# One shared feed-forward block moved into the experts' tail block, and the first stage's order rebuilt

### Which function is being tuned?

```python
# conditioner: v = x, n = 32 tokens of a sequence
q_emb = relu(cond @ W3 + b3)
h = relu(((n * x + sum over tokens of x) * q_emb) @ W2 + b2)
# routing: 64 adapters in F=8 groups of K=8, top 6 kept
scores = softmax(h @ gate_weight.T);  w_dense = scores where in the top 6, else 0
flat = w_dense[:, inv_mapping]                  # (T, 8, 8)
scalar = flat.sum(-1)                           # (T, 8)
soft = softmax(where(flat == 0, -1e9, flat), axis=-1)
# each expert f, I = 176 inner channels, w = soft[:, f]
fused(x, W, qa, qb, scale, w) = x @ W.T + scale * mix_k(w_k * qb_k(qa_k(x)))
xe = h + w @ muW.T
out_f = fused(silu(fused(xe, gate)) * fused(xe, up), down)
# shared block, 352 inner channels
sh = silu(h @ sh_gate.T) * (h @ sh_up.T) @ sh_down.T
return x + sum_f scalar_f * out_f + sh
```

### What does the change do?

One block of the shared feed-forward (8 x 16 = 128 of 352 channels) is taken out of the first stage; each of the 8 experts' tail blocks carries 16 of them in the columns 48 to 63 and 112 to 127, whose weights are fetched by three small transfers per expert, and the tail's scale leaves those rows unscaled. The scaling of the tail goes from GpSimd to VectorE and touches 48 rows. The conditioner's product is taken of `x * q` alone; VectorE adds the sum over the tokens and the bias in PSUM. `h` is computed two chunks ahead. The group softmax takes no maximum. The chunk loop is written out and its parts reordered: the group work of a chunk is done during the next one.

```diff
+FOLD = KR - TAIL
 CW = KR + TAIL
+CF = 2 * KR
+KEPT = ISH - F * FOLD
-SB = [(0, ISH - 2 * P), (ISH - 2 * P, P), (ISH - P, P)]
+SB = [(0, KEPT - P), (KEPT - P, P), (KEPT, P)]
+NB = 2
...
+            def load_fold(e):
+                sp.wait_ge(split_in, e * 16 + 16)
+                e = real(e)
+                up = boot[:, BSG:BSD].rearrange("p (k b g m) -> p k b g m", k=KH, b=NB + 1, g=2)
+                gaps = raw[:, 0:KH * XW].rearrange("p (k m) -> p k m", k=KH)[:, :, XC:XC + CF]
+                gaps = gaps.rearrange("p k (g m) -> p k g m", g=2)[:, :, :, TAIL:KR]
+                for k in range(KH):
+                    sp.dma_start(gaps[:, k], up[:, k, NB, :, bass.ds(e * FOLD, FOLD)]).then_inc(raw_in, 16)
+                sp.dma_start(raw[CW:CF, DN + H:DN + 2 * H],
+                             boot[bass.ds(e * FOLD, FOLD), BSD + NB * H:BOOT]).then_inc(raw_in, 16)
...
# TensorE, first stage
-            def phase1(c, first, last):
-                pe.wait_ge(h_hi, c + 1)
-                pe.wait_ge(h_lo, c + 1)
+            def phase1(c):
                 shared_up(c, 0)
-                if not first:
+                if c == 0:
+                    h_products(1)
+                if c >= 2:
+                    groups_to_rows(c - 2)
+                if c >= 1:
+                    shared_down(c - 1, 1)
+                logits(c)
+                if c >= 1:
+                    weights_to_rows(c - 1)
+                    if c + 2 < NCH:
+                        h_products(c + 2)
...
                     gather(c - 1)
-                    shared_down(c - 1, 2)
...
                 shared_up(c, 1)
-                if last:
-                    pe.wait_ge(hf_ok, NCH)
-                    g_products(0, pA)
-                else:
-                    h_products(c + 1)
-                shared_up(c, 2)
                 shared_down(c, 0)
-                if not first and not last:
-                    groups_to_rows(c - 1)
-                shared_down(c, 1)
...
# TensorE, second stage
-                product(pC[0:CW, :], from_h(n, XC, CW), last=False)
+                product(pC, from_h(n, XC, CF), last=False)
...
-                r = slice(0, CW)
+                r = slice(0, CF)
...
# ScalarE
             def h_high(c):
-                act.wait_ge(h_hi, c)
-                act.wait_ge(h_lo, c)
-                for m in range(KH):
-                    act.wait_ge(h_mm, c * KH + m + 1)
-                    last = act.activation(hf[:, m, :], PS[:, m, :], ACT.Relu, bias=b2s[:, m:m + 1])
-                last.then_inc(hf_ok, 1)
-                act.wait_ge(hf_ok, c + 1)
-                copy(hs[:, 0, :, bass.ds(c * CH, CH)], hf).then_inc(h_hi, 1)
+                act.wait_ge(t_ok, c + 1)
+                act.activation(hs[:, 0, :, bass.ds(c * CH, CH)], PS[:, 0:KH, :], ACT.Relu).then_inc(h_hi, 1)
...
+            def phase1(c):
+                shared_silu(c, 0)
+                logit_rows(c)
+                if c == 0:
+                    h_high(1)
+                if c >= 2:
+                    group_rows(c - 2)
+                logits_copy(c)
+                shared_high(c, 0)
+                if c >= 1:
+                    routed_rows(c - 1)
+                if c >= 2:
+                    group_rows_high(c - 2)
+                if c == NCH - 1:
+                    g_high(0, pA)
+                logits_exp(c)
+                if c >= 1:
+                    groups_exp(c - 1)
+                load_silu()
+                shared_silu(c, 1)
+                if 1 <= c < NCH - 2:
+                    h_high(c + 2)
+                shared_high(c, 1)
...
# VectorE
+            def h_sums(c):
+                dve.wait_ge(h_mm, c + 1)
+                dve.tensor_reduce(vs.rearrange("p (k b) -> p k b", k=KH),
+                                  PS[:, 0:KH, :].rearrange("p k (b s) -> p k b s", s=SEQ), AX, ALU.add).then_inc(sum_ok, 1)
+                dve.wait_ge(sum_ok, c + 1)
+                v = vs.rearrange("p (k b) -> p k b", k=KH)
+                dve.tensor_tensor(v, v, b2s.unsqueeze(2).broadcast_to([P, KH, CB]), ALU.add).then_inc(bias_ok, 1)
+
+            def h_total(c):
+                dve.wait_ge(bias_ok, c + 1)
+                t = PS[:, 0:KH, :].rearrange("p k (b s) -> p (k b) s", s=SEQ)
+                dve.scalar_tensor_tensor(t, t, float(SEQ), vs.unsqueeze(2).broadcast_to([P, KH * CB, SEQ]),
+                                         ALU.mult, ALU.add).then_inc(t_ok, 1)
+
+            def h_low(c):
+                dve.wait_ge(h_hi, c + 1)
+                cols = bass.ds(c * CH, CH)
+                dve.scalar_tensor_tensor(hs[:, 1, :, cols], PS[:, 0:KH, :], 0.0, f32(hs[:, 0, :, cols]),
+                                         ALU.max, sub).then_inc(h_lo, 1)
...
+            def groups(c):
+                flat = PS[:, bank_of(c), TT * E:2 * TT * E].rearrange("p (j e) -> p j e", j=TT)
+                dve.wait_ge(z_exp, c + 1)
+                dve.scalar_tensor_tensor(z, flat, 0.0, z, ALU.not_equal, ALU.mult).then_inc(z_ok, 1)
+                dve.wait_ge(z_ok, c + 1)
+                dve.wait_ge(soft_ok, c)
+                dve.tensor_reduce(gs, z.rearrange("p j (f k) -> p (j f) k", k=K), AX, ALU.add).then_inc(gs_ok, 1)
...
+                dve.reciprocal(gs, gs).then_inc(gr_ok, 1)
...
+            def phase1(c):
...
+                if c < NCH - 1:
+                    h_low(c + 1)
+                weights(c - 1)
+                shared_mul(c, 0)
+                shared_add(c - 1)
+                select(c)
+                group_totals(c - 1)
+                if c + 2 < NCH:
+                    h_sums(c + 2)
+                    h_total(c + 2)
...
+                groups(c - 1)
+                shared_mul(c, 1)
...
                 with when(dve, t, (16,), more):
                     n = cur
+                    dve.wait_ge(scl_in[n.p], n.same * 16 + 16)
+                    dve.wait_ge(silC[n.p], n.now)
+                    dve.tensor_tensor(sC[OWN, :], sC[OWN, :], scl[n.p][OWN, :], ALU.mult).then_inc(scC[n.p], 1)
                     dve.wait_ge(scC[n.p], n.now)
...
# GpSimd
+            def x_times_q(c):
+                pool.wait_ge(x_in, c * 16 + 16)
+                pool.wait_ge(q_ok, 1)
+                pool.wait_ge(h_mm, c)
+                xs = y[:, :, bass.ds(c * CH, CH)].rearrange("p k (b s) -> p k b s", s=SEQ)
+                qc = q[:, :, bass.ds(c * CB, CB)].unsqueeze(3).broadcast_to([P, KH, CB, SEQ])
+                pool.tensor_tensor(xq.rearrange("p k (b s) -> p k b s", s=SEQ), xs, qc, ALU.mult).then_inc(xq_ok, 1)
...
                 with when(pool, t, (16,), more):
-                    pool.wait_ge(scl_in[cur.p], cur.same * 16 + 16)
-                    pool.wait_ge(silC[cur.p], cur.now)
-                    pool.tensor_tensor(sC, sC, scl[cur.p], ALU.mult).then_inc(scC[cur.p], 1)
...
+                    pool.wait_ge(scl_in[cur.p], cur.same * 16 + 16)
                     pool.wait_ge(silA[cur.p], cur.now)
                     pool.tensor_tensor(sA, sA, scl[cur.p], ALU.mult).then_inc(scA[cur.p], 1)
```

More of the change, by code:

```diff
@@ L61 @@
 BW2, BSG, BSD = 0, KH * H, KH * H + KH * SGW
-RSG, RSD = 0, KH * SGW
+SGK = NB * 2 * P
+RSG, RSD = 0, KH * SGK
 BOOT = BSD + 3 * H
 CONSTS = P + 3
-NEG = -1.0e9
+TINY = 1.0e-30
 GONE = -3.0e38
@@ L223, in real, with bank_of @@
             return nc.s_assert_within(e, 0, F - 1, skip_runtime_bounds_check_because="left out in the last pair")
[L225 to L230, removed]
+        def bank_of(c):
+            return 3 if c == NCH - 1 else 2
         block = ctx.enter_context(nc.Block())
@@ L263, in _ @@
             load_rest(0)
-            with sp.Fori(3, NCH) as c:
+            with sp.Fori(3, 6) as c:
+                load_x(c)
+            load_fold(0)
+            with sp.Fori(6, NCH) as c:
                 load_x(c)
@@ L288, in next_rest, with load_unit @@
                 load_rest(e)
-            with sp.Fori(0, NCH - 2) as c:
+            with sp.Fori(0, NCH - 3) as c:
                 store(c)
-            next_split(1)
-            next_rest(1)
-            def load_unit(n):
+            def load_unit(n, fold=None, more=None):
                 e = real(n.e)
@@ L307, in load_unit @@
                              ).then_inc(wexp_in[n.p], 16)
+                if fold is not None:
+                    with sp.If(more):
+                        load_fold(fold)
                 sp.wait_ge(gB_mm[n.p], n.same)
@@ L339, in _ @@
                 with when(sp, t, (15, 16), more):
-                    load_unit(nxt)
+                    if t in (8, 16):
+                        load_unit(nxt, cur.e + 1, more)
+                    else:
+                        load_unit(nxt)
                     load_gate_rows(nxt)
@@ L367, in _, with h_products @@
             mm.then_inc(q_mm, 1)
[L369 to L373, removed]
+            def h_products(c, halves=None):
+                pe.wait_ge(xq_ok, c + 1)
+                pe.wait_ge(h_lo, c)
                 for m in range(KH):
```

(167 more changed lines are left out.)

337 lines of the change are left out of this document (121 added, 216 removed).

### Where does the old version spend its time?

How to read it: one execution, slowest core, us unless ns; L and a number is a source line. 1 busy time by engine, 2 the same in 40 slices (tenths; PEclk the granted TensorE clock), 3 DMA queues, 4 the chain that set the end, 5 groups by cost and what they waited for, 6 DMA issues and landing times.

```text
span 930.7 us, 14672 instructions
## 1 busy us (share of the span) xinstructions
PE 889.2 (96%) x3716; PEld 679.3 (73%) x3716; DVE 723.9 (78%) x1016; ACT 582.6 (63%) x930; POOL 377.8 (41%) x318
## 2 busy tenths in 40 slices
PE   5999999799999999999999999999999999999996
PEld 2666776567777777777777777777777777777774
DVE  4699987578877887788778877887788778877784
ACT  3566565576666666666666666666666666666663
POOL 3556564344434443444344424342444244422221
PEclk9999999999999999999999999999999999999999
DMA  6300110532242224222422242224222422222233
GB/s 218 107 24 23 30 40 23 164 86 72 71 137 66 73 70 138 65 73 71 137 66 71 70 137 67 71 70 137 67 71 70 137 68 70 72 67 70 74 97 145
DMA packets 39791, 78.77 MB, mean 85 GB/s; under 512 B 4640, under 2 KB 6048, under 8 KB 39776
## 3 DMA queue, kind: packets, MB, share of 16 engines
q1 hardware_dynamic: 36608, 68.87, 24.6%
q10 hardware_dynamic: 3168, 9.73, 2.9%
HBM read 70.06 MB, written 8.52 MB: 84 GB/s over the span
## 4 chain that ended last, share of the span: by engine, by line
PE 74%; DVE 14%; ACT 4%; issue 4%; SPq 1%; DMA 1%; POOL 1%; DVEq 1%; ACTq 0%; POOLq 0%
PE ps L357 72%; ACT arena_r L570 2%; ACT arena_f L570 2%; DVE arena_f L848 2%; DVE arena_r L945 1%; DVE arena_f L994 1%; DVE arena_f L1003 1%; DVE arena_f L975 1%; DVE arena_f L972 1%; DVE arena_r L1005 1%; DVE arena_r L947 1%; DVE y L857 1%; DVE arena_f L839 1%; DVE arena_f L916 1%; PE ps L450 1%
## 5 line engine op out<-in xcount | busy, mean ns | idle before, releaser
L570 ACT ACTIVATE arena_r<-arena_f 64x512 fp32r<-64x512 f32 (+3 forms) x480 | 301.7, 630 | 186.5 <-DVE arena_f L994 97.9
L357 PE MATMUL ps<-h_split,arena_r 128*128 (+3 forms) x1056 | 277.6, 402 | 2.4 <-DVE h_split L811 2.4
L1121 POOL TENSOR_TENSOR arena_f<-arena_f 128x512 f32<-128x512 f32 x64 | 82.5, 1290 | 393.4 <-ACT arena_f L701 393.4
L357 PEld LDWEIGHTS ps<-h_split,arena_r 128*128 128x128 f32 (+1 forms) x1056 | 197.1, 188 | 55.4 <-issue 7.9
L357 PE MATMUL ps<-arena_r 128*128 128x512 f32 (+5 forms) x784 | 204.3, 397 | 2.1 <-DVE arena_r L977 1.7
L357 PE MATMUL ps<-h_split,W_even 128*128 (+3 forms) x768 | 202.2, 399 | 0.3 <-DVE a_packed L862 0.3
L357 PEld LDWEIGHTS ps<-arena_r 128*128 128x128 f32 (+5 forms) x784 | 144.5, 186 | 38.9 <-DVE arena_r L977 2.1
L357 PEld LDWEIGHTS ps<-h_split,W_even 128*128 128x128 f32 (+1 forms) x768 | 142.7, 186 | 38.1 <-issue 2.3
L357 PE MATMUL ps<-arena_r,W_even 128*128 128x512 f32 (+4 forms) x640 | 165.5, 395 | 3.3 <-DMA arena_r<-packed_scratch 3.3
L357 PEld LDWEIGHTS ps<-arena_r,W_even 128*128 128x128 f32 (+4 forms) x640 | 118.7, 186 | 34.5 <-issue 3.8
L1125 POOL TENSOR_TENSOR arena_f<-arena_f 128x512 f32<-128x512 f32 x64 | 112.9, 1765 | 41.6 <-ACT arena_f L744 41.6
(11 more groups left out here) (95 smaller groups left out, 867.9 us busy)
## 6 DMA issues: line engine op xcount, KB each, us to landing
arena_f<-soft_scratch SPq DMA_DIRECT2D x128, 256.0 KB, 3.4
arena_r<-packed_scratch SPq DMA_DIRECT2D x192, 48.0 KB
arena_f<-soft_scratch SPq DMA_DIRECT2D x64, 128.0 KB
raw<-in_raw ACTq DMA_DIRECT2D x6, 996.0 KB, 4.7
y<-in_xT SPq DMA_DIRECT2D x8, 512.0 KB, 4.0
out_T<-y SPq DMA_DIRECT2D x8, 512.0 KB, 3.6
packed_scratch<-arena_r SPq DMA_DIRECT2D x24, 128.0 KB
scales<-in_scale ACTq DMA_DIRECT2D x6, 368.0 KB, 5.3
```

What stands on the lines that cost most here:

```text
L357: mm = pe.matmul(out, lhsT, rhs, start=first and n == 0, stop=last and n == len(parts) - 1)
L570: return act.activation(out, in_, ACT.Copy)
L1121: pool.tensor_tensor(sC, sC, scl[cur.p], ALU.mult).then_inc(scC[cur.p], 1)
```

### What were the times without the change?

| | before |
|---|---|
| median of 3 runs | 934.15 us |
| profiled execution: its own time / its span | 932.51 us / 930.7 us |
| granted TensorE clock, mean | 0.992 |
| busy TensorE / VectorE / ScalarE / GpSimd | 889.2 / 723.9 / 582.6 / 377.8 us |

### Did it help?

Change in run time: -2.9%.

The kernel after the change takes 905.98 us (median of 4 runs, 904.97 to 908.17; before 934.1): a ratio of 0.9706, 95% interval 0.9688 to 0.9724. Its profiled execution took 908.17 us, with a span of 906.4 us.

The account below looks back on a forecast made before the run. The prediction took TensorE to set the pace where the change acts. It summed 934 - 38 (dropped products) + 7 (waits) = 903 us, with nothing for start, hand-over or second stage, and forecast 904 us, 8 times in 10 between 894 and 917.

Parts of the forecast that it names:

- the pace: First stage: TensorE, busy 18.99 of 20 us against VectorE's 17.39, was taken to set the time of a chunk.
- The ceiling of 8 x 4.7 = 38 us: First stage: most the change could save, 18 of 54 products or 4.7 us dropped from each chunk.
- VectorE's 12 us a chunk: First stage: VectorE's work per chunk after the change, against about 13.5 us for TensorE.
- The forecast wait of 0.9 us a chunk: First stage: next up product waits for a SiLU and a VectorE product behind the group work, 7 us in all.
- no net change: Start and hand-over to the second stage: claimed to add or save nothing overall.
- should cost nothing there: Second stage: products keep their number and 512 columns with the moved channels in empty tail columns, so no added time.
- The strongest way to the other side: Second stage: added VectorE scaling pass costs 64 x 0.7 = 45 us, total about 941 us; slower given 0.04.
- the small weight transfers, which the forecast put at nothing: Second stage: transfers following each expert's load were said to have a whole unit to land.
- -31 us forecast for the first stage: First stage: 38 us saved by dropped products, less 7 us of added waits.
- 0 for the second stage: Second stage: no time gained or lost in the sum, with TensorE busy for 287 of 290 us.

### Why was the prediction right in its sum and wrong in its terms?

The forecast was 904 us (894 to 917); 905.98 us was measured. The terms came out otherwise, and the errors nearly cancelled: that the sum was right to 2 us is luck.

**What bounds the first stage.** The prediction read TensorE's 19 busy us of 20 as the pace, and so made the removed products worth their own time. That step failed. The chunk was at the same time a closed ring of about 18.8 us (each piece waits for the one before, and the last starts the next turn), in which VectorE worked 11.2 us in one piece between two transpositions of the logits, and the removed products are not on that ring. With the products removed and nothing else changed the kernel took 942.3 us, 1.1% longer than before: TensorE only waited longer (3.24 us a chunk instead of 0.95) and its clock, as the mean of a stretch of 20 us, fell from 1.00 to 0.91. With the order rebuilt and the products left in it took 931.1 us, a ratio of 0.9995, and TensorE's own work filled an 18.7 us chunk. **The main cause of the gain is that the change does both at once**: its new order takes the top 6, the weights, the add to y and part of the group work off the ring (VectorE's part falls from 11.2 to 5 us), and its move takes 18 products away from TensorE. Only together do they bring the chunk from 18.83 to 15.10 us; chunks 2 to 6 give 20.5 us. How the ring's part divides among the reordered pieces is read from the trace and was not tested piece by piece.

**The size of a product.** The ceiling of 8 x 4.7 = 38 us took the busy time of a record, 0.263 us. Twelve up products follow each other in 2.84 us, 0.237 us each, so 18 of them are 4.3 us and the ceiling 34 us. VectorE's 12 us a chunk was near: 16.66 busy us of 20 are 12.6 us of 15.10. The forecast wait of 0.9 us a chunk for VectorE's product of gate and up is there: 0.95 us.

**Start and hand-over: "no net change".** In the profiled runs these stretches grew by 9.0 us: +1.9 us to the first up product, +5.7 us in chunks 0 and 1, +1.4 us in the hand-over; and the forecast had counted chunks 0 and 1 among the eight that get shorter. Some 3.4 us of it is work that only moved: with `h` taken two chunks ahead, eight products of `h` more fall into chunks 0 and 1, and chunk 6 has none. The rest shows as waits and clock. TensorE waits 4.5 us (2.4 before) for `h` of chunk 0, whose sums and bias VectorE now adds behind the product, and then three times 2.8 to 3.0 us in chunks 0 and 1; products behind these waits ran at half clock. Part of this was shown: with products that nobody reads in those waits the clock stayed at 1.00 and the kernel took 900.5 us (ratio 0.9659, against 0.9706). Another part is a VectorE pass over 128 x 4 values that took 4.23 us beside GpSimd's passes; with that pass on ScalarE chunk 0 was 5.1 us shorter in the profile, in part because the clock fell less far, but the measured ratio (0.9696) can't be told from the change's.

**The second stage: "should cost nothing there".** It gained 10.2 us. The strongest way to the other side, at 941 us, VectorE's added pass of 0.7 us on the path of every unit, had the sign wrong: the pass was added, but with GpSimd's scaling gone another VectorE pass fell from 1.78 to 0.69 us, so that VectorE's last low part, which TensorE waits for in every unit, is ready 0.4 us earlier. With the scaling put back on GpSimd the kernel took 917.1 us: 46 units away from the switches of experts took 11.31 instead of 11.15 us each (7.4 us), and the seven at a switch 2.7 us more (from one unit's start to the next). A second change of VectorE's order, which the forecast didn't name, makes the low rows of the next expert's weights behind that last low part and not ahead of it; with only these made early again the kernel took 918.7 us, and nearly all of it lies in the seven units at a switch (12.70 instead of 11.16 us, 10.8 us). Each alone costs as much as the whole gain. The two don't add up to twice the gain, because at a switch they overlap (12.38 us in the kernel before, which has both), and because the seven units behind a switch got 4.7 us longer in all with the change. Why they did was not tested; the small weight transfers, which the forecast put at nothing, are issued about there, and behind the first switch TensorE waited 1.6 us for packed weights.

So -31 us forecast for the first stage was -14 us with its start and hand-over, and 0 for the second stage was -10 us; the rest of the measured 28 us is that the profiled execution after lies 2.2 us above its kernel's median and the one before 1.6 us below.

### What carries over to other kernels?

A busy share of 95% doesn't prove that an engine sets the pace: follow the chain of work through one whole turn of the loop, and ask whether the work to be removed lies on it; if it doesn't, removing it yields waits. Where two limits are nearly equal, a change that removes only one of them shows nothing, and both parts have to be put in before either is judged. When a pass moves between VectorE and GpSimd, look up what ran beside it at its old place: its neighbours' times change too. A wait too short to be listed can still cost: 0.16 us in each of 46 units was 7.4 us here.

### What did the runs show of the hardware?

A VectorE pass can be held up by GpSimd for many times its own length: in the kernel after a pass of the same kind over 128 x 32 values takes 0.18 us (L932), and one over 128 x 4 took 4.23 us. That negation of the maxima (128 x 4) in the kernel after, and GpSimd's passes beside it (start, us):

```profile
33.86 4.23 DVE L895 TENSOR_SCALAR arena_f<-arena_f 128x4 f32<-128x4 f32 x1
38.03 0.07 DVE L896 MEMSET arena_f<- 128x8 f32 x1
```

```profile
33.70 1.26 POOL L1132 TENSOR_TENSOR arena_r<-arena_f,arena_r 96x512 fp32r<-96x512 f32 x1 [15.82 <-ACT arena_r L612]
34.92 1.91 POOL L1094 TENSOR_TENSOR arena_f<-y,q_emb 128x1024 f32<-128x1024 f32 x1
36.80 1.26 POOL L1100 TENSOR_TENSOR raw<-raw,scales 128x512 f32<-128x512 f32 x1
38.02 0.72 POOL L1102 TENSOR_TENSOR raw<-raw,scales 64x256 f32<-64x256 f32 x1
```

It began 0.16 us after a GpSimd pass and ended with the third in a row; in later chunks it takes 1.14 us, on ScalarE 0.21 us. The Trainium skill, page "SBUF — State Buffer", section "Who interferes with whom", says that a VectorE instruction that uses the port pair shared with GpSimd, or has two inputs in SBUF while GpSimd reads there, excludes a GpSimd instruction, and that the second to issue blocks until the first finishes. The trace agrees that the later one is blocked (4.23 us here, 1784 ns instead of 686 ns in the second stage), but the block lasted through three GpSimd passes, not one.

TensorE's clock in the start: the granted clock was 0.50 at 20 to 25 us, after a wait of 4.46 us, and 1.00 there in the kernel whose waits were filled with products; the same twelve up products took 5.34 and 3.04 us.
